# Which unit of each block VectorE moves out of PSUM in the edge counting

### What does this kernel compute?

```python
out = jax.ops.segment_sum(alpha[:, None] * h[src], dst, num_segments=N)
...
mask = jnp.concatenate([edge_type == r, jnp.ones((N,), dtype=bool)])
...
ssum = jax.ops.segment_sum(score, A, num_segments=n)
```

### What was edited?

VectorE moves unit 4 (the fifth, a whole one) of the same block behind its fourth chunk, and ScalarE moves unit 10, the half unit. VectorE's move waits for unit 4's products and for the stage buffer to be stored, and no longer for the last total of the block before. TensorE's waits follow: the sum that needs unit 4 waits for VectorE, and the matmul that opened the rotation of banks at the start falls away. The branch for wide windows is changed alike.

```diff
--- before.py
+++ after.py
@@ -462,7 +462,7 @@
     CHUNK = 12
     CHUNKS = [(CHUNK * c, min(CHUNK * c + CHUNK, PITCH)) for c in range(6)]
 
-    BY_DVE = (10,)
+    BY_DVE = (4,)
     by_act = [n for n in range(UNITS) if n not in BY_DVE]
     acts = lambda n: sum(i <= n for i in by_act)
 
@@ -513,11 +513,11 @@
 
             @block.vector
             def _(v):
-                def move_last(i):
-
-                    v.wait_ge(counted, UNITS * i + UNITS)
-                    v.wait_ge(moved, 4 * i + 1)
-                    out, got = unit_move(bass.ds((i + STAGES - 1) % STAGES, 1), 10)
+                def move_fifth(i):
+
+                    v.wait_ge(counted, UNITS * i + UNITS + 5)
+                    v.wait_ge(stored, 64 * i + 64)
+                    out, got = unit_move(bass.ds(i % STAGES, 1), 4)
                     v.tensor_copy(out, got).then_inc(taken_v, 1)
 
                 wide = v.value_load(K.wide[0:1, 0:1], min_val=0, max_val=1)
@@ -535,8 +535,8 @@
                             v.tensor_tensor(col1[:, p0:p1], K.iota_pair[:].unsqueeze(1).to_broadcast(shape),
                                             window_col[:, bass.ds(i * (PITCH // 2) + p0, p1 - p0)].unsqueeze(2)
                                             .to_broadcast(shape), ALU.is_equal).then_inc(hot, 1)
-                            if c == 0:
-                                move_last(i)
+                            if c == 3:
+                                move_fifth(i)
                 with v.Else():
                     def wide_bank(i, k):
 
@@ -553,25 +553,25 @@
                             ins.then_inc(wide_hot, 1)
 
                     with v.Fori(0, NB) as i:
-                        move_last(i)
-                        with v.Fori(0, BANKS) as k:
+                        with v.Fori(0, 10) as k:
                             wide_bank(i, k)
-                move_last(NB)
+                        move_fifth(i)
+                        with v.Fori(10, BANKS) as k:
+                            wide_bank(i, k)
 
             @block.tensor
             def _(pe):
-                pe.sem_inc(counted, UNITS - 1)
-                pe.matmul(K.ps[:, 2, :], K.zeros[0:P, 0:128], K.zeros[0:P], start=True, stop=True).then_inc(counted, 1)
+                pe.sem_inc(counted, UNITS)
 
                 def add_up(i, n, c, before):
 
                     done = i - 1 if before else i
                     if before:
                         pe.wait_ge(taken_a, BY_ACT * i + (acts(8) if c == 2 else BY_ACT))
-                        if c == 3:
-                            pe.wait_ge(taken_v, i + 1)
                     else:
                         pe.wait_ge(taken_a, BY_ACT * i + BY_ACT + acts(3 * c + 2))
+                        if c == 1:
+                            pe.wait_ge(taken_v, i + 1)
                     slot = (i + STAGES - 1) % STAGES if before else i % STAGES
 
                     pe.wait_ge(moved, 4 * i + n + 1)
```

### What did one profiled run look like?

How to read it: one execution, slowest core, us unless ns; L and a number is a source line. 1 busy time by engine, 2 the same in 40 slices (tenths; PEclk the granted TensorE clock), 3 DMA queues, 4 the chain that set the end, 5 groups by cost and what they waited for, 6 DMA issues and landing times. The chain is left out here.

```text
span 2432.5 us, 84159 instructions
## 1 busy us (share of the span) xinstructions
PE 1965.6 (81%) x34156; PEld 1788.7 (74%) x34156; DVE 1929.7 (79%) x3347; ACT 1687.0 (69%) x2496; POOL 150.1 (6%) x120
## 2 busy tenths in 40 slices
PE   5677775997997996789678899889998889969745
PEld 4455554996997995768558888689996889959722
DVE  7898995887887887333489999899998999966864
ACT  4898996666666664020179999699997999837622
POOL 5112110000000000000010000000000000002500
PEclk8999998998998997899889999999999999989967
DMA  4366667433442440737233332233322333125201
GB/s 119 133 249 268 259 248 275 137 121 95 136 135 68 137 135 0 232 114 238 93 101 94 106 92 84 61 94 106 105 73 77 91 92 106 31 85 174 81 0 27
DMA packets 182309, 296.29 MB, mean 122 GB/s; under 512 B 6179, under 2 KB 162060, under 8 KB 182032
## 3 DMA queue, kind: packets, MB, share of 16 engines
q1 hardware_dynamic: 181420, 290.67, 36.7%
q0 software_dynamic: 624, 1.66, 0.2%
HBM read 207.64 MB, written 84.47 MB: 120 GB/s over the span
## 5 line engine op out<-in xcount | busy, mean ns | idle before, releaser
L1434 ACT ACTIVATE relmsk<-relad,relthr 125x625 bf16 (+1 forms) x1080 | 771.1, 807 | 21.1 <-DVE relsel L1491 20.4
L1641 PE MATMUL ps<-relmv,relsel 125*128 125x66 f16 x15000 | 730.9, 196 | 43.7 <-DVE relsel L1491 32.2
L1641 PEld LDWEIGHTS ps<-relmv,relsel 125*128 125x128 f16 x15000 | 678.9, 100 | 62.0 <-DVE relsel L1491 32.7
L1645 PE MATMUL ps<-relmv,relct 125*128 125x132 f16 x3750 | 541.2, 228 | 2.2 <-issue 2.2
L1491 DVE TENSOR_TENSOR relsel<-relmsk,relct 125x1920 f16<-125x1920 bf16 (+1 forms) x375 | 416.7, 1111 | 11.7 <-ACT relmsk L1434 11.7
L1486 DVE SCALAR_TENSOR_TENSOR relsel<-relad,relthr,relct 125x625 f16<-125x625 f16 (+1 forms) x420 | 365.0, 878 | 9.7 <-DVE relnum L1520 5.5
L1645 PEld LDWEIGHTS ps<-relmv,relct 125*128 125x128 f16 x3750 | 245.2, 98 | 2.3 <-issue 2.3
L664 ACT ACTIVATE stage<-ps 125x900 f32 x250 | 220.2, 934 | 1.6 <-PE ps L609 1.3
L609 PE MATMUL ps<-col_room,lo_room 125*128 125x150 bf16 x1575 | 142.7, 232 | 75.8 <-DVE col_room L535 45.8
L609 PEld LDWEIGHTS ps<-col_room,lo_room 125*128 125x128 bf16 x1575 | 110.9, 98 | 116.7 <-ACT stage L664 59.1
L1762 PE MATMUL ps<-parts,ct 125*128 125x128 f16 x2500 | 150.4, 222 | 15.6 <-issue 12.8
(11 more groups left out here) (499 smaller groups left out, 2760.8 us busy)
## 6 DMA issues: line engine op xcount, KB each, us to landing
counts<-stage SPq DMA_DIRECT2D x75, 800.0 KB, 4.8
ct<-counts_all SPq DMA_DIRECT2D x75, 800.0 KB, 4.6
relct<-counts SPq DMA_DIRECT2D x75, 800.0 KB, 5.5
counts_all<-total SPq DMA_DIRECT2D x25, 800.0 KB, 7.1
stage<-counts_all SPq DMA_DIRECT2D x25, 800.0 KB, 4.6
g1ct<-counts_all SPq DMA_DIRECT2D x25, 800.0 KB, 4.7
g2ct<-counts_all SPq DMA_DIRECT2D x25, 800.0 KB, 4.6
relad<-ad_rows SPq DMA_DIRECT2D x12, 1250.0 KB
```

The costliest lines, as they stand in the source:

```text
L1434: act.activation(msk[:, s % 5, n, :, 0:P], ad[:, bass.ds(g % 2, 1), h] .rearrange("p a (b d) -> p (a b) d", d=PAD)[:, :, 0:P], ACT.Relu, b ...
L1641: pe.matmul(K.ps[:, b, 2 * h * F:2 * (h + 1) * F], sel[:, s % 5, h, b], vs[:, (h * 2 + p) * 2 * F:(h * 2 + p + 1) * 2 * F], start=False, s ...
L1645: ins = pe.matmul(K.ps[:, b, 0:2 * HF].rearrange("p (h a f) -> p h a f", h=H, a=2)[:, :, 1], ct[0:P, s // 5, b, s % 5], vs[:, (4 + p) * HF ...
```

### How fast was the old version?

| what | value |
|---|---|
| time, median of 3 runs | 2437.33 us (2434.47 to 2442.04) |
| profiled execution, own time | 2434.18 us |
| its span in the profile | 2432.5 us |
| TensorE matmul, busy | 1965.6 us (81%) |
| VectorE, busy | 1929.7 us (79%) |
| ScalarE, busy | 1687.0 us (69%) |
| GpSimd, busy | 150.1 us (6%) |

### What was predicted before the run?

The prediction took ScalarE and the PSUM rotation to pace the counting stage, and VectorE after the change: 12.3 us a block, 0.55 us less, times 25 is about 14 us off, giving 2423 us, range 2411 to 2438.

### Did it help?

The edit cost 1.5% of the run time.

The changed kernel takes 2474.73 us (2473.98 to 2476.11), against 2438.32 us of the kernel before beside it: ratio 1.0146, 95% interval 1.0131 to 1.0161. It is slower by 36 us; the profiled execution took 2474.72 us, its span 2473.0 us. The loss lies inside the counting stage: the first load of the next stage was issued at 400.03 us before and is at 440.12 us after.

What follows compares the result with a forecast made beforehand.

Steps and rivals of the forecast that it cites:

- ScalarE's path gets shorter: Counting stage: ScalarE gives up a 0.93 us unit, takes a half of about 0.55 us; path up to 0.9 us shorter.
- The whole unit costs VectorE at most 1.25 us and leaves it a load of 12.1 us a block: Counting stage: VectorE's load per block is 11.47 us, minus 0.63 for the half unit, plus 1.25 for the whole.
- the 12.3 us forecast: Counting stage: expected time per block, with joints between the engines, 0.55 us less than before.
- the 14 us of gain forecast: Counting stage: 0.55 us saved per block times 25 blocks, about 14 us, expected to reach the kernel's end.
- VectorE's load sets the period, so dropping its wait is a gain: Counting stage: VectorE drops its wait for ScalarE's total (33.9 us idle); its 12.1 us load then sets the block period.
- GpSimd finding no gap, as the way to the other side: Counting stage: diagonal addition finds no gap, stores start late, ScalarE waits; 13.2 us a block, about 2446 us; slower 0.11.

### Why was the prediction wrong?

The main cause: in 7 of 25 blocks VectorE kept GpSimd out, and the lateness reached ScalarE through the stores. The changed kernel lost VectorE's wait for the block's last total, which stood behind the first chunk. In those 7 blocks GpSimd asked just as VectorE began 12 two-input one-hot instructions back to back, and the addition of the diagonals, 1.34 us on the mean in the kernel before, took 10.9 us; the stores behind it started late, and ScalarE waited 65.7 us in all for the buffer of the totals, against 4.3 before. Without the two additions the changed kernel took 2397.5 us, 77 us less; with the additions kept and VectorE's old wait alone put back it took 2428.6 us, 46 us less.

- **ScalarE's path gets shorter.** Right. ScalarE was busy 271.1 us in the stage in place of 286.4, and waited less for the sums (21.6 us in place of 29.2), since the half unit fills that gap.
- **The whole unit costs VectorE at most 1.25 us and leaves it a load of 12.1 us a block.** The move took 1.09 us. Three blocks of the changed kernel take 44.31 us (347.40 - 303.09, from one long addition to the next); without the 8.25 us wait in them that is 12.02 us a block, close to the 12.3 us forecast. With no diagonal additions at all a block took 11.54 us, and the change was worth 29 us (2426.5 to 2397.5 us, both without additions). So the load was no obstacle: the 14 us of gain forecast were there, and more, once GpSimd was out of the way; with it they were outweighed.
- **VectorE's load sets the period, so dropping its wait is a gain.** This step failed. The wait for the last total, 33.9 us in the kernel before, was counted as idle time to be filled. Without it GpSimd's request came, in every third block, where VectorE then kept it out for 10.9 us, and what set the period was the chain from GpSimd to the stores to ScalarE: 8.25 us every third block, 2.75 us a block. What the wait had given was less the free time than the moment: with the wait put back GpSimd did not use the gap (1.03 us), but asked 0.09 us after VectorE's move from PSUM had begun, and was done in 0.90 us.
- **GpSimd finding no gap, as the way to the other side, at 13.2 us a block and about 2446 us.** The mechanism was named and the time went to that side, but the chance given was 0.11 and the size too small: the three blocks above are 14.8 us each, and the time is 2474.73 us. One addition of 5.64 us among 25 was read as a rarity. It ended at 209.93 us, after VectorE fell idle at 209.17 us, so a gap that the change takes away bounded its length; in the changed kernel such an addition lasts until the next move from PSUM, 10.93 us. The size also hangs on how late the stores become: the 5.64 us cost ScalarE 0.95 us of waiting, the 10.93 us cost 8.25.

A second, smaller cost comes behind the wait. After TensorE had stood 7.17 us, six sums that had taken 1.36 us took 2.50, and the granted clock was 0.70 from 228 to 245 us, against 1.00 over the stage before. A mean of 0.70 is the lower of the clock's two levels, 1.2 GHz, for part of the stretch and 2.4 for the rest. ScalarE then waited 1.46 us for a sum in place of 0.52. Six of the eight waits for stores have a longer wait for a sum behind them, 0.76 to 1.67 us; what they have over 0.52 us adds up to about 5 us, an estimate. No run measured this cost by itself.

The Trainium skill ("SBUF — State Buffer", "Who interferes with whom") says that a VectorE instruction with two SBUF inputs contends with a GpSimd instruction that reads SBUF, and that one with at most one SBUF input, outside the two-port modes, does not. The traces agree: an addition was held for 10.93 us beside one-hot instructions with two SBUF inputs, and with VectorE's old wait put back one ran in 0.90 us beside the move from PSUM.

### What carries over to other kernels?

An idle stretch of VectorE can be what ends GpSimd's longest wait, here 5.64 us with it and 10.93 without: before filling it, look at how long GpSimd's longest instruction is and what ended that one. If a store hangs on a small GpSimd instruction, put that instruction beside a VectorE instruction that reads PSUM (0.90 us here), and see how many microseconds the store can be late before a buffer runs out. A wait that looks like waste may hold two engines in step; here one wait put back gave 46 us.

### What did the runs show of the hardware that was not expected?

GpSimd was not let in at the end of a VectorE instruction: it stayed out through 12 two-input instructions in a row, 214.70 to 224.79 us. The Trainium skill ("SBUF — State Buffer", "SBUF: two separate sides") has whichever instruction starts first take the port pair that both engines share for the whole instruction while the other blocks; here the blocking outlasted the instruction by eleven more, and the measurement decides.

Who wins can hang on next to nothing. In the kernel before, two additions were asked for at 0.67 us into a column instruction; one took 1.18 us and stretched VectorE's next instruction from 0.95 to 1.66 us, the other waited 5.64 us:

```profile
190.84 1.09 DVE L535 TENSOR_TENSOR col_room<-iota_pair,window_col 125x1800 bf16<-125x1800 f16 x1
191.51 1.18 POOL L509 TENSOR_TENSOR stage<-stage,ident 125x375 f16 x1 [10.49 <-ACT total L656]
191.85 1.66 DVE L531 TENSOR_TENSOR lo_room<-iota_pair,window_lo 125x1536 bf16<-125x1536 f16 x1
...
203.62 1.09 DVE L535 TENSOR_TENSOR col_room<-iota_pair,window_col 125x1800 bf16<-125x1800 f16 x1
...
208.08 1.09 DVE L535 TENSOR_TENSOR col_room<-iota_pair,window_col 125x1800 bf16<-125x1800 f16 x1
...
211.22 0.63 DVE L521 CAST stage<-ps 125x450 f32 x1 [2.04 <-ACT total L656]
```

Nor does a run of one-hot instructions shut GpSimd out each time: in the changed kernel an addition asked for 0.48 us into the first of them (at 203.15 us) took 1.23 us. What decides stays open.
